# Joint of two sequences: input tiles loaded an iteration ahead, statistics two steps earlier, rows of head group 0 in two halves

## The chip, the cores and the metric

The kernel runs on one core of one Trainium2 chip. The metric is the device time of one execution in microseconds (us). Its input is 16 sequences of 1024 tokens of width 256, in float32.

## The reference, cut to what matters

```python
x = L0_attn_x                                  # [16, 1024, 256]
x = x + 0.5 * _L0_ffn_ref(_layernorm(x), ...)  # experts, all dropped over capacity
x = x + _L0_attn_ref(_layernorm(x), ...)       # gated mixing, token by token here
x = x + 0.5 * _L0_ffn_ref(_layernorm(x), ...)
x = x + 0.5 * _L1_ffn_ref(_layernorm(x), ...)  # base matmul and routed low-rank experts
x = x + _L1_attn_ref(_layernorm(x), ...)       # causal, 16 heads of width 16, rope
x = x + 0.5 * _L1_ffn_ref(_layernorm(x), ...)

# _L1_ffn_ref, xf = tokens
probs = softmax(xf @ gate_w.T); weights, selected = top_k(probs, 2)
z = einsum('td,erd->ter', xf, lora_A)
out = xf @ base_w.T + base_b + SCALING * einsum('ter,te,eor->to', z, ew, lora_B)
# _L1_attn_ref
q, k = rope(x @ Wq.T), rope(x @ Wk.T); v = x @ Wv.T
out = (softmax(q @ k.T / 4 + causal mask) @ v) @ Wo.T
```

## The kernel before, in words

The program is a row of stages. The first (tiles `t_`, 32 groups of 512 tokens) does the gated mixing and counts the tokens of each expert. Stages for experts within capacity stand behind flags and are skipped in this run. The stage that matters here is `sequence_programs` (tiles `s_`, from some 620 us to the end): for each of 16 sequences it does the second layer's first feed-forward part and the q, k and v projections (`prep`), the attention, and the output projection with the last feed-forward part (`post`).

The stage is a software pipeline over sequences. `iteration(b, p, q)` attends sequence `b`, prepares `p = b + 1` and finishes `q = b - 1`. `sequences` (L946) unrolls the first two iterations and the last two, and loops (L949) over the 14 between; every engine has its own program with the same loop. An iteration is 48 steps and a tail step. A step is one block of 128 keys against 512 queries for a group of four heads: `score` (L1135) fills two PSUM tiles on TensorE, ScalarE exponentiates them (L1240), `weigh_v` (L1154) multiplies with v. There are 4 head groups of 12 steps (`HGSTEPS`). Items of `prep` and `post` are placed at steps by hand, in the tables `PREP` (L684) and `POST` (L695); each engine runs its part of an item when it comes to that step. `prep` items share one PSUM bank, `post` items another.

Semaphores order the engines; each engine works through its program in order, so an engine that waits holds back all that stands behind. The parts that the change and the prediction touch:

- Load of `x` (L1032 to L1036, SP): at step 0 of an iteration SP issues the 1 MB load of sequence `p` into one of three buffers, once the store of sequence `p - 3` has landed.
- Statistics (`stats`, L1342) on VectorE: `stats` 0 waits for that load. GpSimd makes the reciprocal deviation (L185, L187), `norm` (L192) writes the normalised tokens, TensorE turns them (`turn`, L1084), ScalarE copies them (L1212).
- q and k leave in three bfloat16 parts each (`high`, `mid`, `low`): ScalarE and GpSimd make them, SP stores them in device memory (`store_part`, L986), for query and key in each of two halves of 512 tokens, so `j` = 0 to 3. They come back as rows, 96 rows for q and 96 for k of one head group (`rows`, L971): seven DMAs, 1.5 MB, into one of two buffers. Head groups 0 and 2 use buffer 0, 1 and 3 buffer 1. The rows of head group 0 of the next sequence are loaded at step 43, when all parts are stored (L1047 to L1050); those of head group 1 at the end of the iteration (L1060), when the last step of head group 3 is done.
- Sums: VectorE copies each finished output bank (`copy_sums`, L1445), SP moves denominators and halves (`move_sums`, L991). The denominators' reciprocal of the second half of the heads is taken at step 3 of the next iteration (`invert`, L1458), stored and spread over partitions by SP (`spread_recip`, L1008), multiplied in at step 7 (`scale`, L1468); the output projection `wo` (L1126) begins at step 8 and waits for it.
- The store of the finished sequence `q` is issued by SP at step 44 (L1058).

All these DMAs are issued by SP, in one hardware queue over 16 DMA engines.

Of the kernel before, what the change touches and what calls it, by code (L numbers as in the profile page):

```python
# [57 lines left out]
H = 16  # L58
# [458 lines left out]
def moe_programs(m, io, const, stage, src, dst, done):  # L517
# [166 lines left out]
PREP = {  # L684
    2: [("stats", 0)], 3: [("stats", 1), ("norm", 0)], 4: [("turn", 0)], 5: [("turn", 1)], 6: [("norm", 1)],
    8: [("turn", 2)], 9: [("turn", 3)], 10: [("zg", 0)], 11: [("zg", 1), ("bias", 0)], 12: [("zg", 2)],
# [167 lines left out]
def sequence_programs(m, io, const, shifted, tallied=False, after=None):  # L854
# [70 lines left out]
    rest_ready = m.sem("rest_ready")  # L925
    rows_loaded = [m.sem(f"rows_loaded{k}") for k in range(2)]
    within, in_range, out_of_range = m.sb("within", [P, 2, DEN]), m.sb("in_range", [P, 2 + E0]), m.sb("out_of_range", [P, 3])
    seen_ready, ones_ready = m.sem("seen_ready"), m.sem("ones_ready")
# [8 lines left out]
    parts_w = io["parts"].rearrange("b a c e r t -> b a c r e t")  # L937
    parts_r = io["parts"].rearrange("b a c e (i h) t -> b a (c e i) (h t)", h=H)

    recip_w = io["recip"].rearrange("c (n o) t -> c o n t", o=2)  # L940
# [5 lines left out]
    def sequences(eng, iteration, uses_a, uses_b):  # L946
        iteration(None, 0, None)
        iteration(0, 1, None)
        with eng.Fori(1, NB - 1) as b:  # L949
            uses_a.enter(b - 1, N_PREP)  # L950
            uses_b.enter(b - 1, N_POST)
            iteration(b, b + 1, b - 1)
        uses_a.leave(NB - 2, N_PREP)
        uses_b.leave(NB - 2, N_POST)
        iteration(NB - 1, None, NB - 2)
        iteration(None, None, NB - 1)


    def sync(sp):
# [11 lines left out]
        def rows(b, hg):  # L971

            k = hg % 2
            if not (isinstance(b, int) and b == 0 and hg < 2):

                sp.wait_ge(used, b * STEPS + HGSTEPS * (hg - 1) + 2)
# [5 lines left out]
            if shifted:  # L982
                sp.dma_start(q_rows[ROWS:n_rows, k], dram_at(io["shift"], b)[:, hg * HG:(hg + 1) * HG, :])\
                  .then_inc(rows_loaded[k], 16)

        def store_part(b, j, c):  # L986
# [35 lines left out]
        def iteration(b, p, q):  # L1022
            for s in range(STEPS + 1):
# [6 lines left out]
                if b is not None and s in HALF and HALF[s][0] == "recip":  # L1030
                    spread_recip(b, 0)
                if s == 0 and p is not None:  # L1032
                    if not isinstance(p, int) or p >= 3:

                        sp.wait_ge(x_stored, (p - 1) * 16)
                    sp.dma_start(at(x, p % 3), dram_at(x_in, p)).then_inc(x_loaded, 16)  # L1036
                if b is not None and s in (HGSTEPS, 2 * HGSTEPS):
                    rows(b, s // HGSTEPS + 1)
                if p is not None:
                    for kind, j in PREP.get(s, ()):  # L1040
                        if kind == "high":
                            store_part(p, j, 0)
                        if kind == "mid":
                            store_part(p, j, 1)
                        if kind == "low":
                            store_part(p, j, 2)
                            if j == 3:  # L1047
                                for c in range(3):
                                    sp.wait_ge(part_stored[c], p * 64 + 64)
                                rows(p, 0)  # L1050
                if q is not None:
                    for kind, _ in POST.get(s, ()):
                        if kind in BANKED:
                            bank_b.next()
                        if kind == "store":

                            sp.wait_ge(post.free, bank_b.so_far() + 1)
                            sp.dma_start(dram_at(x_out, q), at(x, q % 3)).then_inc(x_stored, 16)  # L1058
            if p is not None:
                rows(p, 1)  # L1060

# [3 lines left out]
    def tensor(pe):  # L1065
# [69 lines left out]
        def score(b, s):  # L1135
            hg, qc, kb = SLOT_OF[s]
            off = max(kb - KQ * qc, 0) * P
            if s % HGSTEPS == 0:
                pe.wait_ge(rows_loaded[hg % 2], (b * 2 + hg // 2 + 1) * per_rows)
            for p in range(2):  # L1140
# [521 lines left out]
```

## Time and profile before

| | |
|---|---|
| median of 3 runs | 3557.73 us (3554.38 to 3561.27) |
| profiled execution, its time | 3570.17 us |
| profiled execution, its span | 3568.4 us |
| TensorE matmul busy | 3037.4 us (85%) |
| ScalarE busy | 1592.6 us (45%) |
| VectorE busy | 1439.5 us (40%) |
| GpSimd busy | 953.3 us (27%) |
| mean granted TensorE clock | 0.925 of full speed |
| DMA queue of SP | 250.71 MB, 28.5% of 16 engines' span |
| one turn of the loop | 174 to 178 us |

Busy shares are means over the span. A profile row gives an engine's group of instructions; the time in square brackets is how long the engine was idle before it, with what released it. SPq, PEldq and the like are an engine's sequencer: it issues DMAs, waits and branches, and that isn't counted as busy. "A joint" below is the stretch between the last step of one iteration and step 8 of the next.

### The profile page before, as it was taken

Reading aid. Unit: us, or ns where it says so; the run is one execution under the profiler, and the core shown is the slowest. Engines: PE = TensorE matmul, PEld = TensorE weight load, DVE = VectorE, ACT = ScalarE, POOL = GpSimd, SP = SyncE. Lnnn points to the kernel's source line nnn. Section 1 sums busy time; section 2 is a strip of 40 time slices with the busy share of each in tenths; the row PEclk is TensorE's granted clock in tenths of the full one; section 3 lists DMA queues with packets and bytes.
Section 4 is the critical chain, followed back from the end, with each engine's and each line's share of the span. In section 5 each row is a group of like instructions: output and inputs, shape, how many; then the busy total and the mean of one; then the engine's idle time right before and its main releaser. Section 6 shows DMA issues by size and latency. Waiting matters only on the chain.

```text
span 3568.4 us, 57747 instructions
## 1 busy us (share of the span) xinstructions
PE 3037.4 (85%) x18772; PEld 1663.1 (47%) x18772; DVE 1439.5 (40%) x5208; ACT 1592.6 (45%) x2211; POOL 953.3 (27%) x721
## 2 busy tenths in 40 slices
PE   8999995579898888888888989797979898989984
PEld 5655663334444444445454545353535353535433
DVE  4666664323334343424242424242424242424222
ACT  2333321145455545555554545454545454545550
POOL 3333332223131313131313131313131322222200
PEclk9999998689999999999999999898989898989996
DMA  2111122043232324242424242424232424242320
GB/s 75 59 59 59 59 62 76 12 91 81 58 94 57 98 53 106 50 107 53 107 47 105 46 105 48 103 49 102 52 99 52 104 49 102 52 99 53 88 64 15
DMA packets 165980, 254.49 MB, mean 71 GB/s; under 512 B 18368, under 2 KB 140352, under 8 KB 153408
## 3 DMA queue, kind: packets, MB, share of 16 engines
q1 hardware_dynamic: 165696, 250.71, 28.5%
q8 instruction: 177, 2.90, 0.4%
q14 instruction: 107, 0.88, 0.1%
HBM read 156.27 MB, written 84.93 MB: 68 GB/s over the span
## 4 chain that ended last, share of the span: by engine, by line
PE 27%; issue 25%; POOL 10%; DMA 8%; DVE 4%; ACT 4%; SPq 3%; DVEq 1%; POOLq 0%; ACTq 0%
PE s_o_bank L1168 8%; PE s_s_tile L1145 6%; DMA s_x<-x_mix 5%; PE s_post_bank L1130 3%; POOL s_rest L1292 3%; DMA s_den<-s_odd_num 3%; PE s_prep_bank L1122 2%; POOL s_turned_qk L1286 2%; POOL s_x L1278 2%; ACT s_probs L1240 2%; POOL s_turned_qk L1287 2%; PE s_prep_bank L1091 2%; SPq L980 2%; PE s_s_tile L1150 1%; ACT s_part L1226 1%
## 5 line engine op out<-in xcount | busy, mean ns | idle before, releaser
L1240 ACT ACTIVATE s_probs<-s_s_tile 128x1024 f32<-128x1024 f32 (+3 forms) x1536 | 1161.0, 810 | 1026.9 <-PE s_s_tile L1150 894.1
L1145 PE MATMUL s_s_tile<-s_q_rows,s_k_rows 96*128 96x512 bf16 (+3 forms) x3072 | 786.9, 342 | 155.7 <-issue 88.6
L1168 PE MATMUL s_o_bank<-s_probs,s_v 128*32 128x512 f32 (+3 forms) x6144 | 686.0, 519 | 0.1
L1145 PEld LDWEIGHTS s_s_tile<-s_q_rows,s_k_rows 96*128 96x128 bf16 x3072 | 275.1, 100 | 865.6 <-issue 424.0
L1150 PE MATMUL s_s_tile<-s_identb,s_mask 128*128 128x128 bf16 x2048 | 408.8, 227 | 0.0
L185 POOL TENSOR_TENSOR s_prep_var_eps<-s_prep_moments,c_eps 128x4 f32<-128x4 f32 x64 | 14.9, 233 | 933.0 <-DVE s_prep_moments L179 933.0
L1116 PE MATMUL s_prep_bank<-s_prep_xnT,s_w_qk 128*128 128x512 f32 x512 | 251.4, 614 | 14.7 <-DVE s_rope L1432 13.6
L380 ACT ACTIVATE t_silu<-t_psG,t_b_ig 128x512 f32<-128x512 f32 x128 | 88.0, 687 | 376.2 <-PE t_psG L311 376.2
L338 PE MATMUL t_psY<-t_w_so,t_silu 128*128 128x256 f32 x1024 | 237.7, 392 | 0.0
L1168 PEld LDWEIGHTS s_o_bank<-s_probs,s_v 128*32 128x32 f32 x6144 | 122.8, 110 | 231.0 <-issue 208.0
L1084 PE MATMUL s_prep_bank<-c_ident,s_prep_xn 128*128 128x128 f32 x512 | 90.1, 305 | 164.2 <-DVE s_prep_xn L192 161.5
L311 PE MATMUL t_psG<-t_xnT,t_w_ig 128*128 128x512 f32 x512 | 226.9, 596 | 0.8 <-ACT t_xnT L371 0.8
L1419 DVE TENSOR_TENSOR s_x<-s_post_bank,s_x 128x512 f32 (+1 forms) x128 | 88.6, 692 | 340.5 <-PE s_post_bank L1108 185.7
L176 DVE BATCH_NORM_STATS2 s_prep_stats<-s_x 128x6 f32 (+1 forms) x256 | 90.0, 414 | 333.9 <-DMA s_x<-x_mix 328.3
L338 PEld LDWEIGHTS t_psY<-t_w_so,t_silu 128*128 128x128 f32 x1024 | 197.7, 196 | 31.4 <-issue 1.0
L1150 PEld LDWEIGHTS s_s_tile<-s_identb,s_mask 128*128 128x128 bf16 x2048 | 207.2, 101 | 0.0
L1278 POOL TENSOR_TENSOR s_x<-s_x,s_half_b 128x2048 f32 (+1 forms) x32 | 145.2, 4539 | 187.1 <-DVE s_post_xn L192 176.2
L1286 POOL TENSOR_TENSOR s_turned_qk<-s_rope 128x512 f32<-128x512 f32 x64 | 94.1, 1470 | 356.4 <-DVE s_rope L1432 356.4
L1212 ACT ACTIVATE s_prep_xnT<-s_prep_bank 128x512 f32<-128x512 f32 x128 | 77.3, 604 | 203.1 <-PE s_prep_bank L1084 203.1
L1297 POOL TENSOR_TENSOR s_part<-s_rest,s_part 128x1024 bf16<-128x1024 f32 x64 | 136.5, 2134 | 96.9 <-ACT s_part L1231 96.9
L1292 POOL TENSOR_TENSOR s_rest<-s_turned_qk,s_part 128x1024 f32<-128x1024 f32 x64 | 136.3, 2130 | 95.4 <-ACT s_part L1226 95.4
L1419 DVE TENSOR_TENSOR s_x<-s_prep_bank,s_x 128x512 f32 (+1 forms) x64 | 44.3, 692 | 275.6 <-PE s_prep_bank L1108 275.6
(160 smaller groups left out, 4010.9 us busy)
## 6 DMA issues: line engine op xcount, KB each, us to landing
parts<-s_part SPq DMA_DIRECT2D x192, 256.0 KB, 2.2
s_q_rows<-parts SPq DMA_DIRECT2D x128, 256.0 KB, 4.4
s_k_rows<-parts SPq DMA_DIRECT2D x64, 384.0 KB, 6.9
t_x<-x SPq DMA_DIRECT2D x32, 512.0 KB, 4.4
x_mix<-t_x_out SPq DMA_DIRECT2D x32, 512.0 KB, 3.2
s_x<-x_mix SPq DMA_DIRECT2D x16, 1024.0 KB, 9.8
s_q_rows<-parts SPq DMA_DIRECT2D x128, 128.0 KB, 3.4
s_k_rows<-parts SPq DMA_DIRECT2D x64, 256.0 KB, 7.7
```

The lines of the kernel that those rows point to most:

```text
L311: last = pe.matmul(psG[f % 2][:], w_ig[:, c, f * P:(f + 1) * P], xnT[:, c, :], start=(c == 0), stop=(c == DC - 1))
L338: last = pe.matmul(psY[t // 2][:, t % 2, :], silu[:, f, t * P:(t + 1) * P], w_so[:, f, :], start=(f == 0), stop=(f == FC - 1))
L1116: last = pe.matmul(side.bank[:], w_qk[:, a, c, eo * P:(eo + 1) * P], side.xnT[:, c, g * QC:(g + 1) * QC], start=(c == 0), stop=(c == DC - 1))
L1145: last = pe.matmul(s_tile[p][:, j, off:QC], k_rows[:, hg % 2, h, kb * P:(kb + 1) * P], q_rows[:, hg % 2, h, qc * QC + off:(qc + 1) * QC], ...
L1150: last = pe.matmul(s_tile[p][:, j, off:off + P], mask[:], identb[:], start=False, stop=True, skip_group_check=True)
L1168: last = pe.matmul(o_bank[n % 2][32 * h:32 * h + 32, off:QC], v[:, col:col + 32], probs[:, s % 2, h, off:QC], start=(kb == 0), stop=(kb >= ...
L1240: act.activation(probs[:, s % 2, 2 * p:2 * p + 2, off:QC], s_tile[p][:, :, off:QC], ACT.Exp, scale=float(HD) ** -0.5).then_inc(exped[p], 1)
L1278: pool.tensor_tensor(at(x, b % 3), at(x, b % 3), row_bcast(half_b[:], TS, [P, TS, D]), ALU.add).then_inc(side.biased, 1)
L1286: pool.tensor_tensor(turned_qk[:, 0, :], rope[:, 0, :], rope[:, 2, :], ALU.subtract)
L1292: pool.tensor_tensor(rest[:], turned_qk[:], part[0][:], ALU.subtract).then_inc(rest_ready, 1)
L1297: pool.tensor_tensor(part[2][:], rest[:], part[1][:], ALU.subtract).then_inc(part_ready[2], 1)
L1419: dve.tensor_tensor(tiles, side.bank[:].rearrange("p (t d) -> p t d", t=2), tiles, ALU.add)\
```

## The change

`PREP` has `stats` 0 at step 0 instead of 2, `stats` 1 and `norm` 0 at step 1 instead of 3, and `norm` 1 at step 5, behind `turn` 1, instead of 6. SP loads `x` of sequence `p + 1` at the end of the iteration that prepares `p`, ahead of the rows of head group 1; the wait for the store of the buffer's last user goes with it and is now for a store of this same iteration. Sequence 0 is still loaded at step 0. So that the last load isn't past the end, the loop has 13 turns and one more iteration is unrolled. The rows of head group 0 are loaded in two halves of 512 tokens, with seven DMAs each: the first after `low` 1 (step 37), the second after `low` 3 (step 43), each when the parts of its tokens are stored; TensorE waits for the first half at step 0 and for the second at step 4. A half row is four pieces of 1 KB, where a whole row was one piece of 8 KB. The first half overwrites the rows of head group 2 and waits for its last step.

```diff
--- before.py
+++ after.py
@@ -682,7 +682,7 @@
 
 TAIL = STEPS
 PREP = {
-    2: [("stats", 0)], 3: [("stats", 1), ("norm", 0)], 4: [("turn", 0)], 5: [("turn", 1)], 6: [("norm", 1)],
+    0: [("stats", 0)], 1: [("stats", 1), ("norm", 0)], 4: [("turn", 0)], 5: [("turn", 1), ("norm", 1)],
     8: [("turn", 2)], 9: [("turn", 3)], 10: [("zg", 0)], 11: [("zg", 1), ("bias", 0)], 12: [("zg", 2)],
     13: [("zg", 3)], 14: [("route", 0)], 15: [("tally", 0)], 16: [("gate_exp", 0)], 17: [("weigh", 0)], 18: [("zturn", 0)],
     19: [("zturn", 1)], 20: [("y", 0)], 21: [("y", 1)], 22: [("y", 2), ("stats", 2)], 23: [("y", 3), ("norm", 2)],
@@ -924,6 +924,7 @@
     part_stored = [m.sem(f"part_stored{c}") for c in range(3)]
     rest_ready = m.sem("rest_ready")
     rows_loaded = [m.sem(f"rows_loaded{k}") for k in range(2)]
+    first_loaded = [m.sem(f"first_loaded{g}") for g in range(NQC)]
     within, in_range, out_of_range = m.sb("within", [P, 2, DEN]), m.sb("in_range", [P, 2 + E0]), m.sb("out_of_range", [P, 3])
     seen_ready, ones_ready = m.sem("seen_ready"), m.sem("ones_ready")
     den_moved, num_moved = m.sem("den_moved"), m.sem("num_moved")
@@ -936,6 +937,7 @@
 
     parts_w = io["parts"].rearrange("b a c e r t -> b a c r e t")
     parts_r = io["parts"].rearrange("b a c e (i h) t -> b a (c e i) (h t)", h=H)
+    parts_h = io["parts"].rearrange("b a c e (i h) t -> b a (c e i) h t", h=H)
 
     recip_w = io["recip"].rearrange("c (n o) t -> c o n t", o=2)
     recip_r = io["recip"].rearrange("c (q n) t -> c q n t", q=NQC)
@@ -946,12 +948,13 @@
     def sequences(eng, iteration, uses_a, uses_b):
         iteration(None, 0, None)
         iteration(0, 1, None)
-        with eng.Fori(1, NB - 1) as b:
+        with eng.Fori(1, NB - 2) as b:
             uses_a.enter(b - 1, N_PREP)
             uses_b.enter(b - 1, N_POST)
             iteration(b, b + 1, b - 1)
-        uses_a.leave(NB - 2, N_PREP)
-        uses_b.leave(NB - 2, N_POST)
+        uses_a.leave(NB - 3, N_PREP)
+        uses_b.leave(NB - 3, N_POST)
+        iteration(NB - 2, NB - 1, NB - 3)
         iteration(NB - 1, None, NB - 2)
         iteration(None, None, NB - 1)
 
@@ -971,7 +974,7 @@
         def rows(b, hg):
 
             k = hg % 2
-            if not (isinstance(b, int) and b == 0 and hg < 2):
+            if not (isinstance(b, int) and b == 0 and hg == 1):
 
                 sp.wait_ge(used, b * STEPS + HGSTEPS * (hg - 1) + 2)
             span = slice(hg * HG * S, (hg + 1) * HG * S)
@@ -982,6 +985,28 @@
             if shifted:
                 sp.dma_start(q_rows[ROWS:n_rows, k], dram_at(io["shift"], b)[:, hg * HG:(hg + 1) * HG, :])\
                   .then_inc(rows_loaded[k], 16)
+
+        def first_rows(b, g):
+
+            for c in range(3):
+                sp.wait_ge(part_stored[c], b * 64 + 32 * (g + 1))
+            if not (isinstance(b, int) and b == 0):
+
+                sp.wait_ge(used, b * STEPS - HGSTEPS + 2)
+            tok = slice(g * QC, (g + 1) * QC)
+            for a, buf in ((0, q_rows), (1, k_rows)):
+                for slot, c, n in RUNS[a]:
+                    sp.dma_start(buf[slot * HD:(slot + n) * HD, 0, :, tok],
+                                 dram_at(parts_h, b)[a, c * HD:(c + n) * HD, 0:HG, tok]).then_inc(first_loaded[g], 16)
+            if shifted:
+                sp.dma_start(q_rows[ROWS:n_rows, 0, :, tok], dram_at(io["shift"], b)[:, 0:HG, tok])\
+                  .then_inc(first_loaded[g], 16)
+
+        def load(p):
+            if not isinstance(p, int) or p >= 3:
+
+                sp.wait_ge(x_stored, (p - 1) * 16)
+            sp.dma_start(at(x, p % 3), dram_at(x_in, p)).then_inc(x_loaded, 16)
 
         def store_part(b, j, c):
             a, g = j % 2, j // 2
@@ -1029,11 +1054,8 @@
                     move_sums(b, COPY_AT[s])
                 if b is not None and s in HALF and HALF[s][0] == "recip":
                     spread_recip(b, 0)
-                if s == 0 and p is not None:
-                    if not isinstance(p, int) or p >= 3:
-
-                        sp.wait_ge(x_stored, (p - 1) * 16)
-                    sp.dma_start(at(x, p % 3), dram_at(x_in, p)).then_inc(x_loaded, 16)
+                if s == 0 and isinstance(p, int) and p == 0:
+                    load(p)
                 if b is not None and s in (HGSTEPS, 2 * HGSTEPS):
                     rows(b, s // HGSTEPS + 1)
                 if p is not None:
@@ -1044,10 +1066,8 @@
                             store_part(p, j, 1)
                         if kind == "low":
                             store_part(p, j, 2)
-                            if j == 3:
-                                for c in range(3):
-                                    sp.wait_ge(part_stored[c], p * 64 + 64)
-                                rows(p, 0)
+                            if j % 2:
+                                first_rows(p, j // 2)
                 if q is not None:
                     for kind, _ in POST.get(s, ()):
                         if kind in BANKED:
@@ -1057,6 +1077,8 @@
                             sp.wait_ge(post.free, bank_b.so_far() + 1)
                             sp.dma_start(dram_at(x_out, q), at(x, q % 3)).then_inc(x_stored, 16)
             if p is not None:
+                if not isinstance(p, int) or p + 1 < NB:
+                    load(p + 1)
                 rows(p, 1)
 
         sequences(sp, iteration, Uses(), bank_b)
@@ -1135,8 +1157,12 @@
         def score(b, s):
             hg, qc, kb = SLOT_OF[s]
             off = max(kb - KQ * qc, 0) * P
-            if s % HGSTEPS == 0:
-                pe.wait_ge(rows_loaded[hg % 2], (b * 2 + hg // 2 + 1) * per_rows)
+            if hg == 0 and kb == 0:
+                pe.wait_ge(first_loaded[qc], (b + 1) * per_rows)
+            if s == 2 * HGSTEPS:
+                pe.wait_ge(rows_loaded[0], (b + 1) * per_rows)
+            if hg % 2 and s % HGSTEPS == 0:
+                pe.wait_ge(rows_loaded[1], (b * 2 + hg // 2 + 1) * per_rows)
             for p in range(2):
 
                 pe.wait_ge(exped[p], b * STEPS + s + 1)
```

## Rows read from the trace of the kernel before

**Rows 1.** The page, part 4: the chain that ended last, by line

```profile
PE s_o_bank L1168 8%; PE s_s_tile L1145 6%; DMA s_x<-x_mix 5%; PE s_post_bank L1130 3%; POOL s_rest L1292 3%; DMA s_den<-s_odd_num 3%; PE s_prep_bank L1122 2%; POOL s_turned_qk L1286 2%; POOL s_x L1278 2%; ACT s_probs L1240 2%; POOL s_turned_qk L1287 2%; PE s_prep_bank L1091 2%; SPq L980 2%; PE s_s_tile L1150 1%; ACT s_part L1226 1%
```

**Rows 2.** Waits, whole span: engine line, what for, us in total, times, longest us

```profile
DVE s_prep_stats L176 <- DMA s_x<-x_mix: 328.3, 16, 23.2
```

**Rows 3.** Timeline of TensorE, a typical joint: start us, us, engine line op, xcount, [idle before]

```profile
1419.61 0.60 PE L1145 MATMUL s_s_tile<-s_q_rows,s_k_rows 96*128 96x512 bf16 x1 [6.32 <-issue]
...
1431.99 0.61 PE L1145 MATMUL s_s_tile<-s_q_rows,s_k_rows 96*128 96x512 bf16 x2 [0.31 <-ACT s_probs L1240]
1440.80 1.12 PE L1084 MATMUL s_prep_bank<-c_ident,s_prep_xn 128*128 128x128 f32 x4 [8.21 <-DVE s_prep_xn L192]
...
1452.23 1.89 PE L1130 MATMUL s_post_bank<-s_w_o,s_attn 128*128 128x256 f32 x8
```

**Rows 4.** Timeline of TensorE, first and last of 14 joints with work on both sides

```profile
892.00 0.39 PE L1145 MATMUL s_s_tile<-s_q_rows,s_k_rows 96*128 96x512 bf16 x1 [2.23 <-DMA s_k_rows<-parts]
...
926.63 1.89 PE L1130 MATMUL s_post_bank<-s_w_o,s_attn 128*128 128x256 f32 x8
...
3175.36 0.61 PE L1145 MATMUL s_s_tile<-s_q_rows,s_k_rows 96*128 96x512 bf16 x1 [7.32 <-issue]
...
3208.86 1.89 PE L1130 MATMUL s_post_bank<-s_w_o,s_attn 128*128 128x256 f32 x8
```

**Rows 5.** Line L949, the loop: duration ns min/median/max, first and last start us

```profile
L949 PEldq COMPARE_BRANCH  x14: 83/8379/8793, 1060.2 to 3344.1; - x14
```

**Rows 6.** Timelines of TensorE and SP at the last joint

```profile
3347.77 0.39 PE L1145 MATMUL s_s_tile<-s_q_rows,s_k_rows 96*128 96x512 bf16 x1 [1.97 <-DMA s_k_rows<-parts]
...
3368.83 0.33 PE L1145 MATMUL s_s_tile<-s_q_rows,s_k_rows 96*128 96x384 bf16 x1
...
3372.24 2.89 PE L1130 MATMUL s_post_bank<-s_w_o,s_attn 128*128 128x256 f32 x8 [3.02 <-DVE s_attn L1472]
...
3352.88 1.78 SPq L980 DMA_DIRECT2D s_q_rows<-parts  x4
...
3364.10 1.26 SPq L1019 DMA_DIRECT2D s_recip_rows<-recip  x2
```

**Rows 7.** SP and VectorE at the typical joint; page part 6: us to landing

```profile
1404.33 1.75 SPq L980 DMA_DIRECT2D s_q_rows<-parts  x4
...
1407.83 0.41 SPq L1058 DMA_DIRECT2D out<-s_x  x1
...
1417.96 2.43 SPq L1006 DMA_DIRECT2D s_num<-s_odd_num  x4
1420.65 2.60 SPq L980 DMA_DIRECT2D s_q_rows<-parts  x4
...
1435.53 1.41 DVE L176 BATCH_NORM_STATS2 s_prep_stats<-s_x 128x6 f32 x4 [21.45 <-DMA s_x<-x_mix]
...
1440.78 0.95 DVE L1466 RECIPROCAL s_recip<-s_den 64x128 f32<-64x128 f32 x1
...
out<-s_x SPq DMA_DIRECT2D x16, 1024.0 KB, 12.1
```

**Rows 8.** Timelines of SP and ScalarE at step 37 of the typical iteration

```profile
1376.21 14.40 SPq L989 DMA_DIRECT2D parts<-s_part  x4
...
1383.43 1.06 ACT L1226 ACTIVATE s_part<-s_turned_qk 128x1024 bf16<-128x1024 f32 x1 [2.13 <-POOL s_turned_qk L1287]
```

**Rows 9.** Windows: us, busy time of PE PEld DVE ACT POOL, PEclk, DMA share, GB/s

```profile
1426.00:1427.00 1.00, 1.00 (x7) 0.77 (x6) 0.00 (x0) 0.21 (x1) 0.00 (x0) 0.50 1.04 229
1433.00:1434.00 1.00, 0.00 (x0) 0.00 (x0) 0.00 (x0) 0.77 (x1) 0.00 (x0) 1.00 1.11 349
```

**Rows 10.** Timelines of TensorE and SP at the first joint

```profile
747.37 0.61 PE L1145 MATMUL s_s_tile<-s_q_rows,s_k_rows 96*128 96x512 bf16 x1 [11.33 <-DMA s_k_rows<-parts]
...
764.33 1.09 PE L1084 MATMUL s_prep_bank<-c_ident,s_prep_xn 128*128 128x128 f32 x4 [4.07 <-DVE s_prep_xn L192]
...
742.63 0.42 SPq L1036 DMA_DIRECT2D s_x<-x_mix  x1
```

## The prediction

> **What bounds the kernel now.** I read the page's chain first, then the waits, then one joint of two sequences engine by engine. The chain gives 5% of the span (some 180 us) to the load of `x`, although that load moves only 16 MB [rows 1]. The waits say where: 16 times VectorE stands before the first statistics of a sequence until `x` has landed, 328.3 us in all [rows 2], though VectorE is only 40% busy. Idle time of VectorE costs nothing by itself; rows 3 show what it costs TensorE. I count from the end of the last V fill (`v` 3, L1122), which ends a sequence's turn on TensorE; in the typical joint that is 1413.29. TensorE is then idle 6.32 us, works, is idle 8.21 us before the first transpose of the next sequence (`turn` 0), and starts the output projection (`wo` 0, step 8) at 1452.23, that is at +38.9 [rows 3]. Over the 14 joints that have work on both sides `wo` 0 starts at +36.9 in the first, +40.8 in the last, and +39.6 in the mean of the 14 [rows 4]. Everything the change touches lies between +0 and `wo` 0; behind it I leave the iteration as it is. So the unit of account is the start of `wo` 0.
>
> The first idle stretch looks like the wait on the rows of head group 0. It isn't, in 13 of the 14 joints: TensorE's sequencer executed the loop's branch 14 times, with a median of 8.4 us, and 0.08 us where it left the loop [rows 5]. Where no backward branch lies between, the idle time was 2.2 us (889.77 to 892.00) and, in the last joint, 2.0 us [rows 4, 6]. So the rows are worth about 2 us of the 6.3 at most; the rest is code, fetched while the rows (from 1404.33) and the 1 MB store (1407.83) use the DMA engines [rows 7].
>
> The second idle stretch is the load. SP reaches it last: four small moves of sums (1417.96), seven row DMAs (1420.65 on), then `x`; VectorE gets it at 1435.53 [rows 7]. That is 14.9 us from the first row DMA to the landing of 2.5 MB.
>
> **The change, part by part.** *Load of `x` an iteration ahead, statistics at steps 0 and 1.* VectorE no longer waits. Its block from first statistics to the reciprocal (L1466) takes 5.25 us [rows 7], now from about +3 to +6 (its own loop code comes first, as TensorE's) instead of +22.2, so `turn` 0 is ready at +8 to +11. It is needed at step 4, 13 us after TensorE's restart by row times (1419.61 to 1432.59) [rows 3]: the 8.21 us go. GpSimd's part of the statistics moves with them; its program has nothing between `low` 3 and step 7 but them. Covered; if the cover fails, `turn` 0 is late by what the statistics are late.
>
> What is late next: `wo` 0. It needs the reciprocals of the sequence before: sums moved, `recip` stored, spread, scaled. This chain runs on SP and the same DMA queue. The new load stands on SP in front of seven row DMAs and of the `recip` store, and it waits for the output store of sequence b-1 (issued 1407.83, median 12.1 us to landing, so +6.6) [rows 7]. Behind that wait are the row DMAs of head group 1 (needed at step 12, after `wo` 0: slack enough) and the `recip` store. Before, the same 2.5 MB stood ahead of it, but VectorE's wait hid that.
>
> The last joint shows this chain with no `x` load and VectorE free: row DMAs from 3352.88, `recip` landed at 3364.10, `wo` 0 at 3372.24, which is +26.4; TensorE had nothing to do for 3.02 us [rows 6]. Its tail from `recip` landed to `wo` 0 is 8.1 us. With `x` in the queue I take 14.9 us for the 2.5 MB. The load can be issued 2.7 us after the sums' first DMA has landed (1417.96 to 1420.65): that landed at +4.7 behind 2.5 MB; with 0.75 MB fewer ahead, between +0 and +4.7, taken +2. So **data path**: 2 + 2.7 + 14.9 + 8.1 = +27.7. Bounds: +25.4 (landing at -0.3) and, with the store landing at +6.6 as now, 6.6 + 14.9 + 8.1 = +29.6.
>
> **TensorE's path** to `wo` 0: in the last joint from restart to the end of the last score before `wo` 0, 3347.77 to 3369.16, 21.4 us, a stretch at 1.2 GHz included; plus three sets of four transposes, each at half of the 1.12 us that a set took at 1.2 GHz [rows 3], 1.7: 23.1 us from the restart. Restart: +2.0 (as without a branch) to +7.3 (as in the worst joint of rows 4), taken +5, since fewer bytes stand before the code: +28.1, bounds +25.1 and +30.4. The later of the two paths decides: +28. **Gain per joint 39.6 - 28 = 11.6; 14 joints: 162 us.**
>
> Code: the Trainium skill, "Runtime: NRT & Kernel Launch", section "Instruction fetch mechanics", says a taken branch whose target isn't in the window forces a DMA fetch of the target page. The trace agrees on the stall (8.4 us against 0.08) [rows 5]. The page knows no dependence on the load of the queues; by it alone the restart stays at +7 but in the one joint that the shorter loop unrolls, and the sum is rival B's, 139 us instead of 168.
>
> *Head group 0 in two halves.* Seven more DMAs on SP at step 37, 3.1 us of issue by the seven of now (1404.33 to 1407.5), behind a wait of some 2 us for the last part's store. SP's store of `low` 1 goes out at 1376.21; the next item, `high` 2, is ready when ScalarE ends at 1384.49 [rows 8]. 1376.6 + 2 + 3.1 = 1381.7: 2.8 us of slack, cost nothing; without the cover each microsecond comes on top of the store that the next `high` waits for. TensorE's new waits (first half at step 0, second at step 4, some 8 us after the restart) are met: the second half is issued from -9.0, and in the last joint all the rows, twice its bytes, were in at +2.0 [rows 6]. The halves are 1 KB pieces where they were 8 KB. The rows argue for that: 229 GB/s in a stretch of row loads, 349 in one of the 1 KB pieces of `x` [rows 9]; no cost taken, a gain of up to 1.5 us in the queue stays in the bounds.
>
> Against it, the Trainium skill, "DMA: Bandwidth & Descriptors", sections "Bandwidth" and "Anatomy of one DMA", has the rule to batch DMAs to 1 MiB and a fixed 2 us in each; as an estimate from it, seven more DMAs would cost 14 us a sequence, if each stood alone and on the path. Rows 9 show the queue full, where fixed parts overlap; I set it at 0 and keep it in rival F.
>
> *First joint* (736.04). `x` was issued at 742.63 behind 14 row DMAs, `turn` 0 started at 764.33, +28.3 [rows 10]. The load now passes seven of them, 3.2 us, with half the rows ahead of it already in: at +3.4, landing some 10 us later, `turn` 0 5 us behind: +18.4. Gain 10 (5 to 14). *Last joint*: the 3.02 us idle go: 3 (0 to 3.5).
>
> *Clock.* The granted clock was 0.50 (1.2 GHz) at 1426 and 1.00 (2.4 GHz) at 1433, and TensorE had idled 6.3 us before the first [rows 3, 9]. Less idling should return some cold time, part of which sits in the 21.4 us already; a wait left before `wo` 0 could cool it again. I charge 0.5 us a joint, 7 in all (between a loss of 15 and a gain of 10).
>
> **Sum:** 162 - 7 + 10 + 3 = 168 us. From the profiled execution's own 3570.2: 3402. That execution lies 12.4 us above the median of the runs; the same step from 3557.7 gives **3389**.
>
> **The rivals.** *A, as above*, 58%: `wo` 0 near +28.
> *B, code binds*, 16%: the fetch takes as long whatever stands in the queues; restart at +7, `wo` 0 at +30.1. For: a median of 8.4 us and a longest of 8.8, so nearly a constant. Against: the load around them was always the same too. Gain 9.5 x 14 + 13 = 146, less 7: 3419. The page on fetch mechanics, as cited, speaks for it.
> *C, the queue binds harder*, 11%: the load in front pushes the `recip` store to +25; `wo` 0 at +33. Gain 6.6 x 14 + 13 = 105: 3452.
> *D, all of it*, 10%: small rows, early code, warm clock; `wo` 0 at +24.5. Gain 15.1 x 14 + 17 = 228: 3330.
> *E, nothing*, 2%: the reciprocal chain needed until +39 anyway. Against: +26.4 in the last joint. 3557.
> *F, slower*, 3%: SP, blocked at step 37 by the wait for the parts' stores and the seven issues, holds the stores of parts 2 and 3; ScalarE and GpSimd wait for `part`, the second half comes late and TensorE stands at step 4. It decides from about 12 us of delay a joint; at 15, 15 x 14 - 168 = +42: 3600. The slack of 2.8 us at the first store, and 8 us at step 4, speaks against it. (The batching rule of the DMA page points this way.)
>
> **Numbers.** A with all its worst ends gains (39.6 - 30.4) x 14 + 5 - 15 = 119 (3439), with all its best (39.6 - 25.4) x 14 + 10 + 14 + 3 = 226 (3332). The range 3335 to 3453 holds A, B and the nearer part of C and D. A change under 0.2% (7 us) can't be told from none. Faster 0.95, same 0.02, slower 0.03.
>
> **What would show it.** Right: VectorE's wait for `x` gone but for the start; the 8.2 us before L1084 gone; a wait before L1130 of 0 to 3 us instead, behind `recip_rows`; `wo` 0 at +28; period 163 us instead of 175. B: the branch still takes 8 us. C: recip landing later than +20. Wrong at the root: `wo` 0 still beyond +35, or steps 37 to 47 longer.

## The result, and the profile after

The changed kernel takes 3394.99 us (median of 4 runs, 3393.73 to 3400.48) against 3559.5 us of the kernel before on the same chip: ratio 0.954, with a 95% interval of 0.9524 to 0.9555, 165 us less. Forecast were 3389 us and a range of 3335 to 3453. The profiled execution took 3395.58 us, with a span of 3393.7 against 3568.4. The profiled execution before lies 10.7 us above the median of its kernel, that after at its median, so the two spans differ by 174.7 us where the medians differ by 165.

Part 1 of the page (busy us of each engine) and the chain by line, which answers to [rows 1]:

```profile
PE 3012.8 (89%) x18772; PEld 1656.2 (49%) x18772; DVE 1438.7 (42%) x5208; ACT 1591.3 (47%) x2211; POOL 952.7 (28%) x721
...
PE s_o_bank L1194 8%; PE s_s_tile L1171 7%; DMA s_x<-x_mix 4%; PE s_post_bank L1152 3%; PE s_prep_bank L1144 2%; POOL s_rest L1318 2%; ACT s_probs L1266 2%; POOL s_x L1304 2%; POOL s_turned_qk L1312 2%; PE s_post_bank L1128 2%; PE s_prep_bank L1113 2%; PE s_s_tile L1176 1%; POOL s_turned_qk L1313 1%; SPq L1031 1%; PE s_prep_bank L1106 1%
```

Busy times are what they were; TensorE's share rose from 85% to 89% because idle time went. The load of `x` is still in the chain, at 4% where it was 5%. Why it is still there is the main lesson. The waits over the whole span, the first to be held against [rows 2]:

```profile
DVE s_prep_stats L176 <- DMA s_x<-x_mix: 172.2, 16, 14.2
...
PE s_prep_bank L1106 <- DVE s_prep_xn L192: 76.7, 16, 27.4
```

VectorE still waits for `x` 16 times, 172.2 us where it was 328.3. It was forecast to be gone. TensorE's wait before the transposes, the second row, fell from 161.5 to 76.7 us.

The joints fall into two groups by the time at which VectorE has `x`: +9.2 to +11.9 in eight ("early"), +13.7 to +15.0 in six ("late"). An early joint, against [rows 3] and [rows 7]; the last V fill ends at 1536.62. First TensorE's timeline (start us, us, engine, line, operation, count, idle before), then VectorE's and SP's:

```profile
1539.84 0.39 PE L1171 MATMUL s_s_tile<-s_q_rows,s_k_rows 96*128 96x512 bf16 x1 [3.21 <-issue]
...
1552.08 0.60 PE L1171 MATMUL s_s_tile<-s_q_rows,s_k_rows 96*128 96x512 bf16 x2 [0.31 <-ACT s_probs L1266]
1552.71 0.66 PE L1106 MATMUL s_prep_bank<-c_ident,s_prep_xn 128*128 128x128 f32 x4
...
1562.61 1.99 PE L1152 MATMUL s_post_bank<-s_w_o,s_attn 128*128 128x256 f32 x8
```

```profile
1547.44 1.41 DVE L176 BATCH_NORM_STATS2 s_prep_stats<-s_x 128x6 f32 x4 [10.03 <-DMA s_x<-x_mix]
...
1552.68 0.95 DVE L1492 RECIPROCAL s_recip<-s_den 64x128 f32<-64x128 f32 x1
...
1561.32 1.23 DVE L1498 TENSOR_TENSOR s_attn<-s_num,s_recip_rows 128x1024 f32<-128x1024 f32 x1 [4.14 <-DMA s_recip_rows<-recip]
...
1527.52 1.77 SPq L999 DMA_DIRECT2D s_q_rows<-parts  x4
...
1531.08 0.41 SPq L1078 DMA_DIRECT2D out<-s_x  x1
...
1537.00 2.85 SPq L1031 DMA_DIRECT2D s_num<-s_odd_num  x4
1540.27 0.40 SPq L1009 DMA_DIRECT2D s_x<-x_mix  x1
1540.92 2.23 SPq L983 DMA_DIRECT2D s_q_rows<-parts  x4
...
1553.66 1.53 SPq L1037 DMA_DIRECT2D recip<-s_recip  x2
1556.34 1.26 SPq L1044 DMA_DIRECT2D s_recip_rows<-recip  x2
```

TensorE restarts at +3.2 (before: +6.3). SP issues the load at 1540.27, +3.65 (before: behind the rows, above +12). VectorE has `x` at +10.8, takes the reciprocal at +16.1, and `wo` 0 starts at +26.0 (before: +38.9). Nothing separates the transposes from the scores in front of them: TensorE's path of 22.8 us from its restart sets this joint. Scaling ends 0.06 us before `wo` 0 (1561.32 + 1.23 against 1562.61), so the data path is level with it. The loop's branch (duration in ns, min/median/max), against [rows 5]:

```profile
L951 PEldq COMPARE_BRANCH  x13: 83/4850/5097, 1040.8 to 3017.2; - x13
```

A late joint, last V fill ended at 2192.53, TensorE and then VectorE:

```profile
2195.82 0.39 PE L1171 MATMUL s_s_tile<-s_q_rows,s_k_rows 96*128 96x512 bf16 x1 [3.29 <-issue]
...
2212.42 1.11 PE L1106 MATMUL s_prep_bank<-c_ident,s_prep_xn 128*128 128x128 f32 x4 [4.06 <-DVE s_prep_xn L192]
...
2224.29 1.89 PE L1152 MATMUL s_post_bank<-s_w_o,s_attn 128*128 128x256 f32 x8
...
2207.15 1.41 DVE L176 BATCH_NORM_STATS2 s_prep_stats<-s_x 128x6 f32 x4 [13.83 <-DMA s_x<-x_mix]
...
2212.39 0.95 DVE L1492 RECIPROCAL s_recip<-s_den 64x128 f32<-64x128 f32 x1
...
2221.45 1.23 DVE L1498 TENSOR_TENSOR s_attn<-s_num,s_recip_rows 128x1024 f32<-128x1024 f32 x1 [2.36 <-DMA s_recip_rows<-recip]
```

Here VectorE has `x` at +14.6, 4 us later than in the early joint. TensorE stands 4.06 us before the first transpose, which begins at +19.9, and `wo` 0 at +31.8, nearly 6 us later than in the early joint. The other 2 us are the clock. One microsecond inside the wait and one behind it (busy time of PE, PEld, DVE, ACT and POOL, granted clock, DMA share, GB/s):

```profile
2209.00:2210.00 1.00, 0.00 (x0) 0.00 (x0) 0.82 (x4) 0.53 (x1) 0.77 (x2) 1.00 0.41 66
2213.00:2214.00 1.00, 1.00 (x7) 0.33 (x9) 0.97 (x2) 0.43 (x1) 0.58 (x2) 0.50 0.00 0
```

The granted clock fell from 1.00 to 0.50 (2.4 to 1.2 GHz) while TensorE waited, and from the first transpose to `wo` 0 it took 11.9 us, against 9.9 in the early joint and 9.6 in joints of e4, where nothing waits for `x`. In the 14 joints `wo` 0 starts at +25.9 to +31.8, mean +28.6: six near +26, one at +27.2, one at +28.4, six above +30.9. Gain per joint 39.6 - 28.6 = 11.0, times 14 = 154 us. At the first joint the first transpose moved from +28.3 to +18.7, at the last `wo` 0 from +26.4 to +20.4, which gives 10 and 6 us. Between `wo` 0 and the next joint the iteration is as long as before (135.8 us before, 135.7 after in the mean of 14). These terms give 170 of the 174.7 us of span. Every further run is read by the same measure; between `wo` 0 and the next last V fill all of them have 135.0 to 135.9 us in the mean of 14.

### The profile page after: what moved, and what is told of

Its sections match the earlier page's. It is cut to its first block, busy times and chain, and to the rows that moved or that the text cites. A ratio compares the mean times of both kernels' runs of the same rounds, so it can differ in the third digit from the quotient of the medians.

```text
span 3393.7 us, 57661 instructions
## 1 busy us (share of the span) xinstructions
PE 3012.8 (89%) x18772; PEld 1656.2 (49%) x18772; DVE 1438.7 (42%) x5208; ACT 1591.3 (47%) x2211; POOL 952.7 (28%) x721
## 4 chain that ended last, share of the span: by engine, by line
PE 28%; issue 26%; POOL 9%; DMA 6%; DVE 5%; ACT 4%; SPq 2%; DVEq 1%; POOLq 0%; ACTq 0%
PE s_o_bank L1194 8%; PE s_s_tile L1171 7%; DMA s_x<-x_mix 4%; PE s_post_bank L1152 3%; PE s_prep_bank L1144 2%; POOL s_rest L1318 2%; ACT s_probs L1266 2%; POOL s_x L1304 2%; POOL s_turned_qk L1312 2%; PE s_post_bank L1128 2%; PE s_prep_bank L1113 2%; PE s_s_tile L1176 1%; POOL s_turned_qk L1313 1%; SPq L1031 1%; PE s_prep_bank L1106 1%
## 5 line engine op out<-in xcount | busy, mean ns | idle before, releaser
L1171 PE MATMUL s_s_tile<-s_q_rows,s_k_rows 96*128 96x512 bf16 (+3 forms) x3072 | 774.1, 338 | 93.5 <-ACT s_probs L1266 48.0
L1194 PE MATMUL s_o_bank<-s_probs,s_v 128*32 128x512 f32 (+3 forms) x6144 | 677.5, 514 | 0.1
L176 DVE BATCH_NORM_STATS2 s_prep_stats<-s_x 128x6 f32 (+1 forms) x256 | 89.9, 414 | 177.8 <-DMA s_x<-x_mix 172.2
L1106 PE MATMUL s_prep_bank<-c_ident,s_prep_xn 128*128 128x128 f32 x512 | 87.1, 297 | 79.5 <-DVE s_prep_xn L192 76.7
L311 PEld LDWEIGHTS t_psG<-t_xnT,t_w_ig 128*128 128x128 f32 x512 | 98.0, 192 | 111.3 <-issue 109.7
```

The source lines that it names most:

```text
L311: last = pe.matmul(psG[f % 2][:], w_ig[:, c, f * P:(f + 1) * P], xnT[:, c, :], start=(c == 0), stop=(c == DC - 1))
L1171: last = pe.matmul(s_tile[p][:, j, off:QC], k_rows[:, hg % 2, h, kb * P:(kb + 1) * P], q_rows[:, hg % 2, h, qc * QC + off:(qc + 1) * QC], ...
L1194: last = pe.matmul(o_bank[n % 2][32 * h:32 * h + 32, off:QC], v[:, col:col + 32], probs[:, s % 2, h, off:QC], start=(kb == 0), stop=(kb >= ...
```

## The experiments

Two ways of reading the joint stood against each other: a serial chain from the landing of `x` through VectorE (S), and the bytes that stand in SP's queue ahead of the `recip` store (Q); beside them TensorE's own path (P).

**e1, the load moved without the halves.**

```diff
-                            if j % 2:
-                                first_rows(p, j // 2)
+                            if j == 3:
+                                for c in range(3):
+                                    sp.wait_ge(part_stored[c], p * 64 + 64)
+                                rows(p, 0)
```

> The changed kernel with head group 0 loaded whole again at step 43; the earlier load of x, the earlier statistics and the shorter loop stay. Theory S (a serial chain: x lands, 5.25 us of VectorE, then about 8.7 us to the end of the spread, then the output projection wo 0, unless TensorE's own path is later): x is issued at +7.5 instead of +12.2, behind no row loads, lands at +14 to +18, and wo 0 starts at +30 to +33, mean +32; TensorE's branch takes its 8 us again. 3559 - 14 x 7.6 - 9 = 3444 us. Theory Q (only the bytes ahead of the recip store in the DMA queue count): 2.5 MB from +7.5, wo 0 at +30.6, 3425 us.

Measured 3451.68 us, ratio 0.9694 (0.9677 to 0.9711). `wo` 0 at +31.4 in the mean of 14. Rows of one joint (last V fill ended at 1550.01) on TensorE, VectorE and SP:

```profile
1556.34 0.61 PE L1169 MATMUL s_s_tile<-s_q_rows,s_k_rows 96*128 96x512 bf16 x1 [6.33 <-issue]
...
1580.99 1.89 PE L1154 MATMUL s_post_bank<-s_w_o,s_attn 128*128 128x256 f32 x8
...
1564.41 1.40 DVE L176 BATCH_NORM_STATS2 s_prep_stats<-s_x 128x6 f32 x4 [13.60 <-DMA s_x<-x_mix]
...
1557.54 0.91 SPq L1009 DMA_DIRECT2D s_x<-x_mix  x1
```

Restart +6.3, load issued at +7.5, `x` at +14.4, `wo` 0 at +31.0. 8 us above S, 27 above Q.

**e2, the halves without the rest.**

```diff
+                if s == 0 and p is not None:
+                    load(p)
-                if not isinstance(p, int) or p + 1 < NB:
-                    load(p + 1)
                 rows(p, 1)
```

with the table `PREP` and the loop of before.

> The kernel before with head group 0 loaded in two halves and nothing else of the change. Theory S: row loads of head group 1 start at +3.6 instead of +7.4, x is issued behind them at +8.5 and lands at +18.5; first statistics there, wo 0 at +33.7, gain 5.9 x 14 = 83: 3476 us. TensorE's branch takes 5 us instead of 8, without any effect on the end. Theory Q gives the same order of landing, 3.6 + 14.9 + 8.1 = +26.6, if VectorE's wait for x did not matter: 3377 us.

Measured 3497.14 us, ratio 0.982 (0.9802 to 0.9839); `wo` 0 at +34.7 to +35.9, mean +35.2. TensorE, VectorE and SP at the joint after 1571.73:

```profile
1574.89 0.39 PE L1168 MATMUL s_s_tile<-s_q_rows,s_k_rows 96*128 96x512 bf16 x1 [3.15 <-issue]
...
1594.89 1.11 PE L1103 MATMUL s_prep_bank<-c_ident,s_prep_xn 128*128 128x128 f32 x4 [7.35 <-DVE s_prep_xn L192]
...
1606.88 1.89 PE L1149 MATMUL s_post_bank<-s_w_o,s_attn 128*128 128x256 f32 x8
...
1589.62 1.41 DVE L176 BATCH_NORM_STATS2 s_prep_stats<-s_x 128x6 f32 x4 [17.09 <-DMA s_x<-x_mix]
...
1580.20 0.41 SPq L1008 DMA_DIRECT2D s_x<-x_mix  x1
```

TensorE restarts 3 us earlier than in e1 and ends 4 us later: it stands 7.35 us before the first transpose, so the restart is worth nothing while `x` is late. Q falls by 120 us; S was 21 us too low, since `wo` 0 came 17.3 us after the statistics began, where I had taken 15.2. Alone, the two parts bring 109 and 64 us, together 165: nearly their sum. The halves work through `x` as well. In e2 less stands ahead of its load: against the kernel before, its issue moves from +12.6 to +8.4 in the mean, the first statistics from +22.5 to +18.0, and `wo` 0 by 4.4 us. With both parts the issue goes from +8.1 (e1) to +3.6.

**e3, the statistics back at steps 2, 3 and 6.**

```diff
-    0: [("stats", 0)], 1: [("stats", 1), ("norm", 0)], 4: [("turn", 0)], 5: [("turn", 1), ("norm", 1)],
+    2: [("stats", 0)], 3: [("stats", 1), ("norm", 0)], 4: [("turn", 0)], 5: [("turn", 1)], 6: [("norm", 1)],
```

> The changed kernel with the statistics back at steps 2, 3 and 6. Theory S: VectorE has nothing else to do before them and waits for x until +10 to +15 in either place, so 0 +- 3 us: 3395. Rival: the two steps count; then each joint loses up to two steps (4 us), 14 x 4 = 56: 3451 us.

Measured 3404.7 us (3387.4 to 3412.3), ratio 0.9555 (0.9529 to 0.9581), which overlaps the changed kernel's interval: no difference that can be measured. VectorE takes its items in order and has none in front of these: in all 14 joints it is idle from +0.8 until `x` has landed, as in the changed kernel.

**e4, `x` really ahead: four buffers, loaded at step 34 of the iteration before.**

```diff
-    x = m.sb("x", [P, 3, TS, D])
+    x = m.sb("x", [P, 4, TS, D])
...
-            if not isinstance(p, int) or p >= 3:
+            if not isinstance(p, int) or p >= 4:
 
-                sp.wait_ge(x_stored, (p - 1) * 16)
+                sp.wait_ge(x_stored, (p - 2) * 16)
...
+                if s == 34 and p is not None and (not isinstance(p, int) or p + 1 < NB):
+                    load(p + 1)
```

> The changed kernel with four buffers for x instead of three, and x of the next sequence issued at step 34 instead of at the end of the iteration: 1 MB less at the joint, VectorE never waits for x but in the first sequence. Theory S: recip at +7 to +11, so the reciprocal chain is ready by about +22, and TensorE's own path from its restart, 22.8 us, is what is left: wo 0 at +26 in all 14 joints instead of +28.6 in the mean, and the first joint's first transpose at +12 instead of +18.7: 3395 - 36 - 7 = 3352 us. Rival P (TensorE's path binds already everywhere): within 10 us of 3395. Rival: the load at step 34 delays the stores of parts, slower than 3395.

Measured 3334.3 us, ratio 0.9361 (0.9344 to 0.9378), 61 us below the changed kernel and 18 below S, the lowest forecast. TensorE and VectorE at the joint after 1511.05:

```profile
1514.34 0.54 PE L1171 MATMUL s_s_tile<-s_q_rows,s_k_rows 96*128 96x512 bf16 x1 [3.29 <-issue]
...
1536.33 1.89 PE L1152 MATMUL s_post_bank<-s_w_o,s_attn 128*128 128x256 f32 x8
...
1514.39 1.41 DVE L176 BATCH_NORM_STATS2 s_prep_stats<-s_x 128x6 f32 x4 [2.55 <-issue]
...
1532.16 1.23 DVE L1498 TENSOR_TENSOR s_attn<-s_num,s_recip_rows 128x1024 f32<-128x1024 f32 x1 [1.02 <-DMA s_recip_rows<-recip]
```

VectorE starts at +3.3, and the profile shows nothing that it waits for ("issue"); in the two joints without a branch it starts at +0.9 and +1.2, so this is its own code after the branch. Scaling is done 2.9 us before `wo` 0 (1532.16 + 1.23 against 1536.33): TensorE's path alone is left. e4 also takes 1 MB out of the queue ahead of the `recip` store, which starts the chain of the reciprocals earlier; that this isn't where the gain comes from is shown by e6 below. The two groups of joints are gone: with a branch `wo` 0 starts at +25.0 to +25.7, in the two joints without one at +20.9 and +20.6. I had taken +26 for all 14. In those two TensorE waits about 1 us for scaling.

**e5, small packets for all rows; e6, the reciprocal ahead of the statistics.** In e5 `rows` (head groups 1 to 3) issues each of its seven DMAs in two halves of tokens, to see whether the size of the pieces that follow `x` in the queue delays it (theory M); e6 is

```diff
-    0: [("stats", 0)], 1: [("stats", 1), ("norm", 0)], 4: [("turn", 0)],
+    1: [("stats", 0)], 2: [("stats", 1), ("norm", 0)], 4: [("turn", 0)],
...
-    3: [("recip", 1)], 7: [("scale", 1)],
+    0: [("recip", 1)], 7: [("scale", 1)],
```

> The changed kernel with the rows of head groups 1 to 3 also loaded in two halves of 1 KB pieces, 14 DMAs instead of 7 each. Theory M (in the slow joints some 40 of the 1024 packets of x sit on one DMA engine between 8 KB row packets of 0.7 us each, and x lands at +13 instead of +9): with 1 KB packets behind it x lands at +9 to +10.5 in all joints, wo 0 at +26 in all, 36 us less than the changed kernel: 3359 us. Rival: the late landing has nothing to do with the packets behind; same two groups of joints, 3395 us, or slower by SP's 3 us more of issue in front of the recip store.

> The changed kernel with VectorE's second reciprocal at step 0 and the statistics behind it at steps 1 and 2. Theory S (x landing, then 5.25 us of statistics in front of the reciprocal): the reciprocal is taken at about +2 to +4 whatever x does, the wait before wo 0 goes, but the first transpose still waits for x: the slow joints gain 2 us, the fast ones nothing, 10 us in all: 3385 us. Theory Q (bytes in the queue): the recip store lands behind 2.5 MB at +18.5, wo 0 at +26.6. If VectorE's order were the whole of it, wo 0 would come at +24 and the run near 3330 us.

e5: 3392.8 us, ratio 0.9522 (0.9506 to 0.9538), the same as the changed kernel, and `x` still at +12.7 to +14 in 5 of 14 joints. Theory M fell. Seven more DMAs for each of these head groups cost nothing either. Nor did their rows move faster: 187 to 203 GB/s between 1546 and 1550, with a DMA share of 1.1 to 1.2, where a stretch of 8 KB pieces had 229 [rows 9].

e6: 3381.6 us, but with runs from 3365 to 3404 (interval 0.9438 to 0.9544), so the time decides nothing. The joint does. VectorE and TensorE at a late joint, last V fill ended at 2189.54:

```profile
2192.76 0.95 DVE L1492 RECIPROCAL s_recip<-s_den 64x128 f32<-64x128 f32 x1 [2.43 <-issue]
2203.80 1.41 DVE L176 BATCH_NORM_STATS2 s_prep_stats<-s_x 128x6 f32 x4 [10.09 <-DMA s_x<-x_mix]
...
2215.97 1.22 DVE L1498 TENSOR_TENSOR s_attn<-s_num,s_recip_rows 128x1024 f32<-128x1024 f32 x1
...
2209.07 1.11 PE L1106 MATMUL s_prep_bank<-c_ident,s_prep_xn 128*128 128x128 f32 x4 [3.55 <-DVE s_prep_xn L192]
...
2221.26 1.03 PE L1152 MATMUL s_post_bank<-s_w_o,s_attn 128*128 128x256 f32 x4
```

The reciprocal is taken at +3.2, scaling is done at 2217.19, 4 us before `wo` 0, and `wo` 0 still starts at +31.7, 12.2 us after the late first transpose. So in late joints the path is `x`, statistics, `turn` 0, then TensorE; the reciprocal's place in VectorE's order, which S counted on, hardly matters. Over the 14 joints the mean of `wo` 0 is +28.6, as in the changed kernel, though the spread of the reciprocals is issued at +17.5 to +19.8 in all of them, and there as late as +23.8.

**e7 and e8, fewer branches.** Both are e4 with

```diff
-        with eng.Fori(1, NB - 2) as b:
-            uses_a.enter(b - 1, N_PREP)
-            uses_b.enter(b - 1, N_POST)
-            iteration(b, b + 1, b - 1)
+        iteration(1, 2, 0)
+        with eng.Fori(0, 12 // U) as i:
+            uses_a.enter(i * U, N_PREP)
+            uses_b.enter(i * U, N_POST)
+            for u in range(U):
+                b = i * U + (2 + u)
+                iteration(b, b + 1, b - 1)
-        uses_a.leave(NB - 3, N_PREP)
-        uses_b.leave(NB - 3, N_POST)
+        uses_a.leave(12, N_PREP)
+        uses_b.leave(12, N_POST)
```

where U is 2 in e7 and 4 in e8.

> Four buffers for x as in the run before, and a loop with two iterations per turn: 6 of the 12 joints that had a backward branch lose it. Theory B (in this version only the branch's code fetch and the cold clock behind it separate wo 0 at +25.2 from the +20.7 of the joints without branch): 6 x 4.6 = 28 us less: 3306 us. Rival: longer code costs as much elsewhere, 3334 us.

> The same with four iterations per turn: 9 or 10 of 12 joints lose the branch. Theory B: 9 x 4.6 = 41 us less than 3334: 3293 us. Rival: 3334 us.

U = 2: 3304.68 us, ratio 0.9287 (0.9271 to 0.9302). U = 4: 3288.98 us, ratio 0.9229 (0.9213 to 0.9244). Both within 5 us of theory B. Of the 12 joints with a branch in e4, five are left in e7 (7 went, where I had counted 6) and two in e8. In e7 the five joints with a branch have `wo` 0 at +25.3 to +26.5, the others at +20.6 to +22.6.

**e9, e10, e11, from the version of e8.** e9 takes the halves away (the edit of e1), e10 puts the statistics back (the edit of e3), e11 unrolls the loop altogether.

> The version with four buffers for x and four iterations per turn (3289 us), with head group 0 loaded whole at step 43 again. With the load of x away from the joint and few branches left, the halves are the only thing between TensorE and the rows: TensorE restarts at +2 to +3.6 instead of -0.16 in the 11 joints without a branch, and loses some clock: 11 x 3 to 11 x 6, 35 to 65 us more, 3325 to 3355 us. Rival: covered by the reciprocal chain (scale at +20), 3289 us.

> The 3289 us version with the statistics at steps 2, 3 and 6. VectorE has nothing in front of them at a joint once x is in early, and an engine runs its items in order, not at a step's time: 0 +- 5 us. Rival: the order of norm 1 behind turn 1 matters, up to 2 us a joint, 3320 us.

> Four buffers for x and all 16 iterations unrolled, no loop in the stage. Theory B: the two joints that still had a branch (wo 0 at +26.4 and +25.2 instead of +21.1) lose it: 10 us less, 3279 us. Rival: straight code streams in while the DMA queues are full and costs more than the branches saved: above 3295 us.

e9: 3359.58 us, ratio 0.944 (0.9422 to 0.9458), 70 us more than e8 and 5 above the range that I had given: 3.8 us in each of 14 joints, 14 at the first joint, which the expectation had left out, and 3.5 at the last. TensorE waits for the rows at the restart and, in all but two of the 14, for scaling before `wo` 0, since 1.5 MB of rows now stand in front of the small moves (joint after 1365.02):

```profile
1366.88 0.39 PE L1172 MATMUL s_s_tile<-s_q_rows,s_k_rows 96*128 96x512 bf16 x1 [1.86 <-DMA s_k_rows<-parts]
...
1390.22 3.60 PE L1157 MATMUL s_post_bank<-s_w_o,s_attn 128*128 128x256 f32 x8 [1.84 <-DVE s_attn L1499]
```

e10: 3285.37 us, ratio 0.9229 (0.9213 to 0.9244), equal to e8. e11: 3271.06 us, ratio 0.9193 (0.9177 to 0.9208), 8 us below theory B, the fastest of all and 124 us below the changed kernel. TensorE and VectorE at its joint after 1494.77:

```profile
1515.39 1.97 PE L1148 MATMUL s_post_bank<-s_w_o,s_attn 128*128 128x256 f32 x8 [0.81 <-DVE s_attn L1494]
...
1514.02 1.22 DVE L1494 TENSOR_TENSOR s_attn<-s_num,s_recip_rows 128x1024 f32<-128x1024 f32 x1 [4.72 <-DMA s_recip_rows<-recip]
```

`wo` 0 is at +20.6, and now it does wait: 0.81 us for scaling, which waits 4.72 us for `recip_rows`. The reciprocal chain over the DMA queue, which the forecast had level with TensorE's path in the changed kernel (+27.7 and +28.1), is alone the bound here and in the joints without a branch of e4, e7, e8 and e10.

## Why the prediction was right

**Which joints, and how to count them.** Right. In the mean, the length of an iteration behind `wo` 0 moved by 0.8 us at most, in any run (135.0 to 135.9), and the period is 164 us where 163 were forecast.

**"VectorE no longer waits", first statistics at +3 to +6.** Wrong, and it is the step that failed. The change calls it an iteration ahead, and I read it so. But the load is issued at the end of SP's iteration, at +3.65 of the joint, and VectorE asks for it at step 0 of its next one: in the early joint above VectorE is idle from +0.8 and, as e4 shows, could begin at +3.3. So the load isn't ahead at all; it is 9 us less late than before. The first statistics came at +9.2 to +15.0, the first transpose at +14.5 to +20.3 instead of +8 to +11. "The 8.21 us go" held in four joints of 14 (0 to 0.2 us left); in two 1.1 and 1.4 us were left, in eight 3.3 to 4.8, among them the two joints without a branch, where an early restart only brings TensorE to the same wait. e4, where `x` is ahead in earnest, has the first statistics at +3.3 to +3.9 (+0.9 and +1.2 without a branch) and gains 61 us more. The prediction had the numbers and contradicts itself: its data path has the load issued at +4.7, and for the first joint it takes "landing some 10 us later, `turn` 0 5 us behind". The same sum gives +19.7 for the other joints; the late ones have +19.0 to +20.3.

**TensorE's path.** Restart taken at +5, measured +2.2 to +3.6 with a branch and without a stop in the two joints that have none; path from there 23.1, measured 22.7 to 23.2 in the four joints where TensorE didn't wait for the transposes. The path is right, the restart was taken 2 us too late, and it is this path, level with scaling, that set `wo` 0 near +26 in those four.

**Data path.** Forecast +27.7. e6 tests it, with the reciprocal out of VectorE's way: scaling starts at +22.8 to +26.7, so `wo` 0 could follow at +24 to +28. The forecast is at the upper end of that. In the changed kernel TensorE waited for scaling in three joints only, 0.1 to 0.8 us (forecast: 0 to 3). The sign of rival C, `recip` landing later than +20, did come in the late joints, whose spread is issued at +22.6 to +23.8; but it was `x` that held VectorE's reciprocal back, and e6 shows that it didn't decide.

So +28 per joint (measured +28.6) came out because three paths end within a few microseconds of each other: a late `x` put back what an early restart gave. Only one of the 14 joints lies near that mean, at +28.4; seven are at +25.9 to +27.2, six at +31.0 to +31.8. The close total (3389 against 3395) is therefore partly luck. The term "first joint" (10, measured 10) is right; "last joint" (3, measured 6) is too small, as the shorter queue also moved the reciprocals forward (+4.4 to +0.8).

**The clock.** The prediction charged 7 us and named the way it could go wrong: a wait left could cool TensorE again. It did, before the transposes and not before `wo` 0. From the first transpose to `wo` 0 the joints take 9.8 to 12.3 us, and 9.6 in e4 wherever neither `x` nor scaling holds TensorE up. In the eight joints where the wait was 3.3 us or more they take 11.4 to 12.3, so the wait costs some 2 us more than its own length.

**The halves.** The slack of 2.8 us on SP at step 37 came out as forecast. SP's timeline there:

```profile
1497.25 2.65 SPq L1014 DMA_DIRECT2D parts<-s_part  x2
1501.91 1.78 SPq L999 DMA_DIRECT2D s_q_rows<-parts  x4
1503.89 1.28 SPq L999 DMA_DIRECT2D s_k_rows<-parts  x3
1507.99 5.96 SPq L1014 DMA_DIRECT2D parts<-s_part  x3
```

The half's DMAs end at 1505.17; the next store of a part goes at 1507.99. The seven further DMAs cost nothing, in e5 14 in place of 7 don't either. The batching rule of the Trainium skill ("DMA: Bandwidth & Descriptors", "Bandwidth") would have spoken against them; it stands beside figures for DMAs issued from GpSimd, as does the fixed 2 us that the prediction took, and SP issues these. No run here shows a loss by more DMAs: here SP had the slack, and e5 took 3392.8 us.

The reason that the prediction gave for small pieces, 229 against 349 GB/s, doesn't hold: the 349 are a stretch of `x`, and e5's rows in 1 KB pieces moved at 187 to 203. No term of the sum rested on it.

**The branch.** Rival B (the fetch takes as long whatever the queues hold) is out: median 8.4 us in [rows 5], 4.85 here. The halves alone make the difference: 8.3 us in e1 (rows whole), 4.85 in e2 (halves), and 8.0 us again in e9 (its two backward branches), where the rows are whole. Less data and smaller pieces came together, and no run separates them. The branch in e1 and in e2:

```profile
L951 PEldq COMPARE_BRANCH  x13: 83/8292/8697, 1046.3 to 3059.3; - x13
L951 PEldq COMPARE_BRANCH  x14: 83/4850/5159, 1057.4 to 3276.5; - x14
```

The Trainium skill ("Runtime: NRT & Kernel Launch", "Instruction fetch mechanics") has the stall of a taken branch and advises unrolling; e7, e8 and e11 agree, with 4.2 to 5.3 us for each branch taken away. What the queue holds changes the stall by 3.5 us; the Trainium skill states no such dependence. In the kernel before that stall was hidden behind `x`, as e2 shows.

**Left open.** Why `x` lands some 4 us later in some joints than in others. In late joints the last 19 to 36 of its 1024 packets (2 to 4%) start 1 to 5 us behind the rest. It isn't the size of the packets behind them (e5).

## What to carry to other kernels

For a prefetch, put three times beside each other: when the buffer comes free, when the load is issued, when the consumer asks. "An iteration ahead" says nothing if issue and use lie on two sides of the same boundary; one more buffer, with the load issued at step 34, turned 165 us into 226. Count a joint from a fixed event to the first event where all paths have met: a saving on one path is worth what the next path leaves, as the restart (3 us earlier and worth nothing in e2; in e4 a joint without the branch is 4.5 us shorter). And once the data is in time, look at the loop itself: a backward branch over a long body cost 4 to 5 us a turn here.

## What the runs showed of the hardware that was not expected

- TensorE's backward branch took 3.4 to 8.8 us in this loop, against some 0.08 us for leaving it, and its length followed what the DMA queue held: 8.4 us (median) with 1.5 MB of rows in 8 KB pieces and a 1 MB store issued just ahead, 4.85 with 0.75 MB of rows in 1 KB pieces and the same store.
- The rows moved no faster in 1 KB pieces than in 8 KB ones: 187 to 203 GB/s in stretches of the former (e5), 229 in one of the latter [rows 9], though `x` and its store, also in 1 KB pieces, reach 349 to 386. Why the rows stay below that is open.
- In a wait of 4.06 us for `x` TensorE's granted clock went from 1.00 to 0.50, and the stretch behind it took 11.9 us, where it takes 9.6 with a granted clock of 1.00 (e4, 1526 to 1537).
- Placing an item two steps earlier in an engine's program did nothing (e3, e10): steps order items, they don't time them.
